# Two rebuilds in the first layer of a four-layer kernel: the first attention in one part with its loads, and the experts with four weight buffers

## What was changed

The block of loads goes; its work stands at the head of the first attention's block, all on SyncE's queue: gates and the four small weights of the attention, then the pieces, then the weights of the slot part (on buffers that the layer owns, as `k.g_wv`). A piece's rounds wait for that piece. The products have the weight stationary, widened with zeros to 32 columns, and the turned rows moving, so that four tiles fill the four quarters of the partitions; a third product of the same form brings 1/std to the same layout. ScalarE copies two of the results out, VectorE makes the scaled query, and the Gram matrix gets two products each round. After the sweep come the slot part's small products (moved here unchanged from `before` of `gather_slots`, where they and their waits are gone), and 16 transposes that bring the keys back to natural layout. In the experts there are four buffers for each weight, refilled when the expert that used them is done; the norm's gain and bias come in one transfer each; normalising goes by quarters, with the transposes of the slots ahead of those of the normalised ones; the last bias joins the add of each expert. The loops of the experts are unrolled.

```diff
@@ -258,44 +258,7 @@
...
-            for q in range(PIECES):
-                rows = slice(q * TILES // PIECES, (q + 1) * TILES // PIECES)
-                b = slice(q * B // PIECES, (q + 1) * B // PIECES)
-                for dst, src in ((k.c, io["ctx_1024"]), (k.x, io["x"])):
-                    sp.dma_start(dst[:, rows, :], src[b].rearrange("(t b) s d -> (b s) t d", b=2))\
-                        .then_inc(k.piece_in[q].sem, 16)
...
+                sp.dma_start(k.gate_in[:, 0:4], row_on_all(io["g_xattn"], 4)).then_inc(gates_in.sem, 16)
+                sp.dma_start(k.gate_in[:, 4:8], row_on_all(io["g_ffn"], 4)).then_inc(gates_in.sem, 16)
+                sp.dma_start(wq[:, :], io["L0_xattn_Wq"]).then_inc(loaded.sem, 16)
+                sp.dma_start(bq[:, :], row_on_all(io["L0_xattn_bq"], C8)).then_inc(loaded.sem, 16)
+                sp.dma_start(wout[:, :, :], io["L0_xattn_Wout"].rearrange("(c t) d -> t c d", t=S)).then_inc(loaded.sem, 16)
+                sp.dma_start(bout[:, :], row_on_all(io["L0_xattn_bout"], D)).then_inc(loaded.sem, 16)
+                for q in range(PIECES):
+                    rows = slice(q * TILES // PIECES, (q + 1) * TILES // PIECES)
+                    b = slice(q * B // PIECES, (q + 1) * B // PIECES)
+                    for dst, src in ((k.c, io["ctx_1024"]), (k.x, io["x"])):
+                        sp.dma_start(dst[:, rows, :], src[b].rearrange("(t b) s d -> (b s) t d", b=2))\
+                            .then_inc(k.piece_in[q].sem, 16)
...
+                sp.dma_start(g_bo[:, :], row_on_all(io[n + "d_bo"], D)).then_inc(slot_loaded.sem, 16)
+                sp.dma_start(slot[:, :], bass.AP(tensor=io[n + "slot_query"].tensor, offset=0,
+                                                 ap=[[0, NB], [D, SL], [1, D]])).then_inc(slot_loaded.sem, 16)
...
+                for r in range(ROUNDS):
+                    part = slice(r * T, (r + 1) * T)
+                    g.wait_ge(*moments.now(r))
+                    g.tensor_tensor(ve[:, part], mv[:, part, 1], k.eps[:, 0:T], ALU.add).then_inc(eps_added.sem, 1)
+                    g.wait_ge(*eps_added.now(r))
+                    g.tensor_tensor(rs[:, part], ve[:, part], k.minus_half[:, 0:T], ALU.pow).then_inc(rstd.sem, 1)
+                    if r == 0:
                         g.tensor_copy(spread[:, :, :, :], k.ident[:, :].rearrange("p (t c) -> p t c", t=32)
                                       .unsqueeze(2).broadcast_to([P, 32, 16, 4])).then_inc(spread_made.sem, 1)
...
             def _(a):
...
+                def evict(r):
+                    out = kq_banks[r % 2]
+                    a.wait_ge(*multiplied.now(r))
+                    if r >= 2:
+                        a.wait_ge(*q_scaled.now(r - 2))
+                    a.activation(rs_on_8[r % 2][:, :], out[:, 2 * P:3 * P], ACT.Identity).then_inc(rs_copied.sem, 1)
+                    a.activation(kT8[:, r, :], out[:, 0:P], ACT.Identity).then_inc(k_copied.sem, 1)
+
+                a.wait_ge(*gates_in.now(0))
+                a.activation(k.gate[:, :], k.gate_in[:, :], ACT.Tanh).then_inc(gated.sem, 1)
                 for r in range(ROUNDS):
                     a.wait_ge(*c_turned.now(r))
                     a.activation(k.cT[:, r * RT:(r + 1) * RT], c_banks[r % 2][:, :], ACT.Identity).then_inc(c_copied.sem, 1)
@@ -410,6 +421,12 @@
                         a.wait_ge(*multiplied.now(r - 2))
                     a.wait_ge(*x_turned.now(r))
                     a.activation(xT[r % 2][:, :], x_banks[r % 2][:, :], ACT.Identity).then_inc(x_copied.sem, 1)
+                    if r:
+                        evict(r - 1)
+                evict(ROUNDS - 1)
+                a.wait_ge(*slot_pe.now(0, 4))
+                a.activation(k.g_eff[:, :, :], kq_banks[1][:, 0:2 * P].rearrange("p (g c) -> p g c", g=2), ACT.Identity)\
+                    .then_inc(w_eff_ready.sem, 1)
...
+                def scale(r):
+                    v.wait_ge(*rs_copied.now(r))
+                    v.wait_ge(*k_copied.now(r))
+                    if r >= 2:
+                        v.wait_ge(*gram_steps.now(r - 2))
+                    v.tensor_tensor(qT8[r % 2][:, :], kq_banks[r % 2][:, P:2 * P], rs_on_8[r % 2][:, :], ALU.mult)\
+                        .then_inc(q_scaled.sem, 1)
...
                 for r in range(ROUNDS):
-                    statistics(r)
-                    if r >= 4 and r % 4 == 1:
-                        natural(r // 4 - 1)
-                    if r >= 4 and r % 4 == 3:
-                        gram(r // 4 - 1)
-                natural(Q4 - 1)
-                gram(Q4 - 1)
-                v.wait_ge(*gram_steps.now(0))
+                    if r + 2 < ROUNDS:
+                        statistics(r + 2)
+                    scale(r)
+                v.wait_ge(*gram_steps.now(ROUNDS - 1))
                 v.tensor_copy(g_sb[0:S, :], g_bank[0:S, 0:S]).then_inc(g_copied.sem, 1)
...
+                for q in range(4):
+                    v.wait_ge(*nat_turned.now(0, q + 1))
+                    v.tensor_tensor(nat[:, 16 * q:16 * q + 16, :],
+                                    wide_banks[q][:, :].rearrange("p (n c) -> p n c", c=PAD)[:, :, 0:C8],
+                                    bq[:, :].unsqueeze(1).broadcast_to([P, 16, C8]), ALU.add).then_inc(nat_ready.sem, 1)
...
                 def products(r):
-                    q = r // 4
-                    if r % 4 == 0 and q >= 2:
-                        pe.wait_ge(*nat_ready.now(0, 2 * q - 2))
-                        pe.wait_ge(*nat_steps.now(0, q - 1))
+                    out = kq_banks[r % 2]
+                    if r >= 2:
+                        pe.wait_ge(*k_copied.now(r - 2))
+                        pe.wait_ge(*q_scaled.now(r - 2))
                     pe.wait_ge(*c_copied.now(r))
                     for t in range(T):
-                        col = tile(r % 4, t) * C8
-                        pe.matmul(kq_banks[q % 2][:, col:col + C8], k.cT[:, tile(r, t) * P:(tile(r, t) + 1) * P], wq[:, :],
+                        part = slice(PAD * t, PAD * t + PAD)
+                        pe.matmul(out[part, 0:P], wq_pad[:, :], k.cT[:, tile(r, t) * P:(tile(r, t) + 1) * P],
                                   start=True, stop=True)
                     pe.wait_ge(*x_copied.now(r))
                     for t in range(T):
-                        col = P + tile(r % 4, t) * C8
-                        last = pe.matmul(kq_banks[q % 2][:, col:col + C8], xT[r % 2][:, t * P:(t + 1) * P], wq_c[:, :],
-                                         start=True, stop=True)
+                        part = slice(PAD * t, PAD * t + PAD)
+                        pe.matmul(out[part, P:2 * P], wq_c[:, :], xT[r % 2][:, t * P:(t + 1) * P], start=True, stop=True)
+                    pe.wait_ge(*rstd.now(r))
+                    for t in range(T):
+                        part = slice(PAD * t, PAD * t + PAD)
+                        last = pe.matmul(out[part, 2 * P:3 * P], rs[:, tile(r, t):tile(r, t) + 1].broadcast_to([P, PAD]),
+                                         k.ident[:, :], start=True, stop=True)
                     last.then_inc(multiplied.sem, 1)
 
...
+                def gram(r):
+                    pe.wait_ge(*k_copied.now(r))
+                    pe.wait_ge(*q_scaled.now(r))
                     for b in range(2):
                         cols = slice(b * S, (b + 1) * S)
-                        last = pe.matmul(g_bank[0:S, 0:S], gt[:, 1, cols], gt[:, 0, cols],
-                                         start=(q + b == 0), stop=(q == Q4 - 1 and b == 1))
+                        last = pe.matmul(g_bank[0:S, 0:S], qT8[r % 2][:, cols], kT8[:, r, cols],
+                                         start=(r + b == 0), stop=(r == ROUNDS - 1 and b == 1))
                     last.then_inc(gram_steps.sem, 1)
...
                     if r % 2 == 0:
                         pe.wait_ge(*k.piece_in[r // 2].now(0))
                     turn(r, k.c, c_banks, c_copied, c_turned)
                     turn(r, k.x, x_banks, x_copied, x_turned)
+                    if r == 0:
+                        pe.wait_ge(*centred.now(0))
                     if r:
                         products(r - 1)
-                    if r >= 4 and r % 4 == 2:
-                        turn_naturals(r // 4 - 1)
-                    if r >= 8 and r % 4 == 0:
-                        gram(r // 4 - 2)
+                    if r >= 2:
+                        gram(r - 2)
                 products(ROUNDS - 1)
-                gram(Q4 - 2)
-                turn_naturals(Q4 - 1)
-                gram(Q4 - 1)
+                gram(ROUNDS - 2)
+                gram(ROUNDS - 1)
+
+                pe.wait_ge(*slot_loaded.now(0))
...
+                for q in range(4):
+                    for n in range(4):
+                        last = pe.transpose(wide_banks[q][:, n * P:(n + 1) * P], kT8[:, 4 * q + n, :], k.ident[:, :])
+                    last.then_inc(nat_turned.sem, 1)
...
```

(129 more changed lines are left out.)

262 lines of the change are left out of this document (97 added, 165 removed).

## The program it belongs to

```python
# layer 0, attention by correlation over lags
q = layernorm(x) @ Wq + bq                 # [B, S, 8]
kk = ctx @ Wq + bq                         # the same weight for keys and values
corr[lag] = mean over batch, channel, s of q[(s + lag) % 64] * kk[s]
take the 11 largest lags, softmax of their values, mix rolled kk by them
x = x + tanh(g_xattn[0]) * (mixed_on_16_heads @ Wout + bout)

# layer 0, slots and experts, with z = layernorm(x)
s   = mha(slot_query, z, z; d_Wq, d_Wk, d_Wv, d_Wo)      # 16 slots per batch
h   = layernorm(s; e_ln_g, e_ln_b)
for e in range(16):                                     # one slot each
    u = silu(h[:, e] @ W1[e] + b1[e]);  g = silu(h[:, e] @ Wg[e] + bg[e])
    s[:, e] += (u * g) @ W2[e] + b2[e]
x = x + tanh(g_ffn[0]) * mha(z, s, s; c_...)
```

## The kernel as it stood

| what | before |
|---|---|
| median of 2 runs | 2452.11 us (2451.95 to 2452.27) |
| profiled execution | 2449.99 us |
| its span | 2448.3 us |
| TensorE matmul busy | 1894.6 us (77%) |
| VectorE / ScalarE / GpSimd busy | 1311.9 / 1034.3 / 454.7 us |
| rate of the input load, 10 to 20 us of the span | 290 GB/s |
| eight transposes of 128 columns in the first sweep, from 40.22 us and from 48.71 us | 1.07 us at the upper clock, 1.95 at the lower |
| first sweep: VectorE statistics, ScalarE evictions of a round | 0.84 + 0.38, 0.60 + 0.60 us |

### One profiled run, no edit

How to read it: one execution, slowest core, us unless ns; L and a number is a source line. 1 busy time by engine, 2 the same in 40 slices (tenths; PEclk the granted TensorE clock), 3 DMA queues, 4 the chain that set the end, 5 groups by cost and what they waited for, 6 DMA issues and landing times. The chain is left out here.

```text
span 2448.3 us, 48363 instructions
## 1 busy us (share of the span) xinstructions
PE 1894.6 (77%) x17608; PEld 1322.3 (54%) x17608; DVE 1311.9 (54%) x2958; ACT 1034.3 (42%) x1535; POOL 454.7 (19%) x583
## 2 busy tenths in 40 slices
PE   4958756667578777768599999999347987999997
PEld 4845544555344444433355555555236884666665
DVE  1258743344388999966265565555795622222220
ACT  1126522344366666645245454544234602333332
POOL 1112100222101011023122222221353421011110
PEclk8579978799789999989699999999556978999998
DMA  5000033000100000000333323332000001000002
GB/s 140 1 8 1 1 103 113 1 0 0 24 2 1 0 0 0 1 6 0 95 79 86 85 82 81 83 83 57 3 0 7 2 5 25 0 0 0 0 0 69
DMA packets 146661, 76.03 MB, mean 31 GB/s; under 512 B 94672, under 2 KB 133345, under 8 KB 146561
## 3 DMA queue, kind: packets, MB, share of 16 engines
q1 hardware_dynamic: 145984, 74.53, 11.6%
q10 hardware_dynamic: 576, 0.14, 0.0%
HBM read 44.98 MB, written 29.65 MB: 30 GB/s over the span
## 5 line engine op out<-in xcount | busy, mean ns | idle before, releaser
L1988 PEld LDWEIGHTS l3f_out<-l3f_w,l3f_hid 128*128 128x128 f32 x1536 | 196.6, 192 | 76.5 <-issue 76.5
L1931 ACT ACTIVATE l3f_hid<-l3f_hidden,l3f_b 128x512 f32<-128x512 f32 x192 | 132.0, 688 | 216.3 <-PE l3f_hidden L1978 216.3
L1988 PE MATMUL l3f_out<-l3f_w,l3f_hid 128*128 128x128 f32 x1536 | 197.3, 275 | 0.0
L1881 DVE SCALAR_TENSOR_TENSOR all_x<-l3f_out,all_gate,all_x 128x512 f32 (+1 forms) x16 | 12.0, 750 | 295.5 <-PE l3f_out L1988 295.5
L2507 PE MATMUL l2x_ctx<-all_cT,l2x_w_k 128*128 (+1 forms) x1024 | 132.9, 284 | 1.4 <-ACT l2x_kA L2430 1.1
L1978 PE MATMUL l3f_hidden<-l3f_ze,l3f_w 128*128 128x512 f32 x256 | 131.0, 594 | 0.0
L2301 POOL TENSOR_TENSOR l2x_pos<-l2x_pos,l2x_barred 128x512 f32<-128x512 f32 x64 | 83.1, 1298 | 255.9 <-DMA l2x_pos<-score_by_offset 177.2
L2507 PEld LDWEIGHTS l2x_ctx<-all_cT,l2x_w_k 128*128 128x128 f32 x1024 | 120.7, 194 | 14.8 <-issue 12.3
L2520 PE MATMUL l2x_ctx<-l2x_w_v,l2x_cT 128*64 128x512 f32 x512 | 124.0, 605 | 2.3 <-ACT l2x_kA L2430 1.5
L2430 ACT ACTIVATE l2x_kA<-l2x_ctx 128x1024 f32<-128x1024 f32 x64 | 65.6, 1025 | 138.2 <-PE l2x_ctx L2507 138.2
L1632 ACT ACTIVATE l1x_pT<-l1x_pt 128x1024 f32<-128x1024 f32 x64 | 65.6, 1024 | 137.1 <-PE l1x_pt L1718 137.1
(11 more groups left out here) (432 smaller groups left out, 4378.0 us busy)
## 6 DMA issues: line engine op xcount, KB each, us to landing
score_by_offset<-l2x_offset_term SPq DMA_DIRECT2D x64, 380.0 KB, 2.3
l2x_pos<-score_by_offset SPq DMA_DIRECT2D x256, 64.0 KB, 2.1
l0e_w<-in_L_ffn_e_W_dram SPq DMA_DIRECT2D x32, 256.0 KB, 2.9
all_c<-in_ctx_dram SPq DMA_DIRECT2D x8, 512.0 KB, 7.3
all_x<-in_x_dram SPq DMA_DIRECT2D x8, 512.0 KB, 7.3
l0e_wg<-in_L_ffn_e_Wg_dram SPq DMA_DIRECT2D x16, 256.0 KB, 3.6
out_dram<-all_x SPq DMA_DIRECT2D x4, 1024.0 KB, 9.3
l3f_w<-in_L_ffn_w_dram SPq DMA_DIRECT2D x4, 256.0 KB
```

Source lines behind the costliest of these rows:

```text
L1931: a.activation(hid[n % HB][:, :], hidden_banks[n % HB][:, :], func, bias=b1[:, e, c:c + 1]).then_inc(activated.sem, 1)
L1988: last = pe.matmul(out_bank[p][:, t * D:(t + 1) * D], hid[o % HB][:, t * P:(t + 1) * P], w2[order[e]][:, c, :], start=(o == 0 and t == 0), ...
```

## Timing with the edit

The edit saved 4.8% of the run time.

| | before | after |
|---|---|---|
| median of 2 runs | 2452.11 us (2451.95 to 2452.27) | 2335.38 us (2335.11 to 2335.65) |
| span of the profiled execution | 2448.3 us | 2333.9 us |
| mean granted clock over the span | 0.875 | 0.896 |
| first transposes of the first sweep start | 35.07 us | 11.82 us |
| Gram matrix copied, the sweep's end | 117.92 us | 49.20 us |

The ratio is 0.9524, 95% interval 0.9483 to 0.9565: 117 us less. The table says at once where most of it came from. At the sweep's end the changed kernel is 68.7 us ahead, at the first transfer after the experts 104.9 us. What comes on top of these 104.9 us came in stages that no line of the diff touches. The profiled execution of the kernel before, at 2449.99 us, was 2.1 us faster than the median of its two runs, so the traces account for 114.4 of the 117 us.

The account below looks back on a forecast made before the run. The prediction took the kernel, where changed, as bound in turn by input loads, TensorE and the expert loop. Savings of 63 + 6.6 + 2 + 6 + 26 = 104 us gave 2348 us, range 2322 to 2380.

Parts of the forecast that it names:

- The first sweep: First attention: rounds start per input piece, products turned round; sweep ends at 55 us (43 full clock, 76 half), saving 63 us.
- The slot preparation: Slot part's small products move into the wait for the small transfer, no longer holding TensorE from 160.4 to 167.0: 6.6 us saved.
- The block boundary: One block boundary less, as the block of loads goes: about 2 us saved.
- The part ahead of the expert loop: Two norm loads instead of 16, normalising by quarters beside transposes; first expert product at about 330 not 335.75: 6 us saved.
- The expert loop: Four buffers bring each expert from 4.43 us, more where weights are late, to 3.1: 26 us saved over 16.

## Afterwards

### Why the prediction was right, and the steps in it that were not

The forecast was 2348 us with a range from 2322 to 2380 us; measured were 2335.38 us. Up to the first transfer after the experts its sum was 104 us and the traces show 104.9 us. The main cause of the faster time is the first sweep, which ended at 49.2 us instead of 117.9 us: 68.7 of the 117 us. The largest part of that is TensorE's clock, granted at 1.00 in place of 0.50 once the products have 128 moving columns: 34.7 us.

- **The first sweep, forecast 63 us, measured 68.7 us, and near it partly by luck.** The forecast put the end of the sweep at 43 us with the upper clock and at 76 us with the lower, and took 55 us, a value between the two. The upper clock was granted, with a round every 2.19 us where 2.2 us had been said, and yet the sweep ended at 49.2 us and not at 43 us. The first transposes start at 11.82 us, sixteen rounds of 2.19 us make 35 us, and what is left of the last round takes 2.3 us more; the forecast's two ends would have needed a start between 6 and 8 us (43 less 35.2 us, 76 less 70.4 us). So a clock put between its levels and an end that came 6 us too early partly cancelled. That the rounds take 4.4 us at the lower clock no run here shows. The 68.7 us have three parts, the first two shown by a run each, the third as what is left. With the loads joined to the old sweep it took 82.8 us as before and ended 23.1 us earlier. With the loads ahead and the old products widened to 128 moving columns, at the same number of instructions, the granted clock went from 0.50 to 1.00 and the sweep took 48.2 us instead of 82.9 us: 34.7 us by the clock alone. From there to the 37.4 us of the changed kernel it is 10.8 us, which are left to the new form itself: products in four column groups at 0.40 us for eight instructions where the widened ones took 1.06 us at the same clock, and no turning back of them in between.
- **What held the clock down** was not in the forecast, which left it open. TensorE had no idle time in the old sweep, 10.00 of each 10 us up to 110 us, and its clock was 0.50 (1.2 GHz); with the same instructions made wider, just as full, it was 1.00 (2.4 GHz). The windows of the kernel before where it fell (TensorE, weight loads, VectorE, ScalarE, GpSimd, granted clock, DMA share, GB/s):

```profile
40.00:50.00 10.00, 10.00 (x58) 10.00 (x58) 2.75 (x20) 2.45 (x5) 4.99 (x3) 0.60 0.01 2
50.00:60.00 10.00, 10.00 (x50) 10.00 (x49) 3.08 (x19) 2.37 (x5) 2.75 (x2) 0.50 0.00 0
```

  By the Trainium skill, "TensorE: Matmul & The Clock Gate", section "What's actually happening", the clock follows how busy TensorE has recently been, and a sustained busy stretch releases it. By busy time in the profile's rows the old sweep would by that rule have had the upper clock. The trace differs: it was at the lower one from near 42 us to its end, and the measurement decides. The profile models where a matmul ends, so its busy time does not say how much of the array was at work. What in the old products held the clock down, beyond their narrow moving operand, no run here shows.
- **The granted clock of the first rounds** has to be read with care in both kernels. The windows say 1.00 from the start, but four transposes took 1.06 to 1.12 us at first (before 35.07 to 37.69 us, changed 11.82 to 13.58 us), as they do at the lower clock, and 0.60 to 0.66 us from 40.22 us and from 16.14 us on. So the changed kernel had the upper clock from about 15 us to the end of its sweep, not from its first instruction.
- **The slot preparation, forecast 6.6 us, measured 7.6 us,** as the lead grew from 67.5 us at the first statistics of the slot part (155.24 against 87.74 us) to 75.1 us at the first transposes. It was right that these transposes wait for the normalised rows alone; the extra 1 us is that they start with the first of the four normalised tiles, 0.64 us after ScalarE begins, where the forecast had them start after the fourth. The small transfer through DRAM, within which the preparation now stands, came back 1.4 us later than before; why is open.
- **The block boundary, forecast 2 us,** can't be told apart in the traces from the earlier start of the sweep.
- **The part ahead of the expert loop, forecast 6 us, measured 5.6 us,** for two reasons together, fewer small transfers and normalising by quarters, which no run separates. Before, the sixteen small norm loads did not hold VectorE: it began to multiply by the norm's gain at 322.12 us, 0.1 us after its normalising had ended at 322.02 us. They held TensorE, whose first product of the stage waited until 319.88 us for the bias loads that stood behind them in the queue, 9.8 us after the first statistics; in the changed kernel it is 4.0 us (239.83 us).
- **The expert loop, forecast 26 us, measured 25.0 us, for a reason that the forecast had only half.** It put the loop at 3.1 us an expert "with four buffers"; measured were 2.97 us on average. From the 4.43 us of an expert before, that makes 21 us over 16 experts; the other 5 us it put on late weights without a number, and the average of 4.64 us before bears that out. With four buffers kept and VectorE's add alone put back behind the product of the same expert, an expert took 4.2 us and the kernel 2354.6 us, and from the experts' first product to the first transfer after them it took 71.6 us, where the changed kernel took 53.1 us and the kernel before 78.1 us. So 18.5 of the 25 us come from the order of VectorE's steps, and 6.5 us from all else in that stage (the buffers, the unrolled loop, the last bias joined to the add), which no run separates. The old loop, unchanged, took 80.4 and 82.2 us in the two kernels that changed the first sweep alone, and the new one 52.3 us in the changed kernel with the loads ahead of its sweep, so these sizes hold to some 4 us. With two buffers, each refilled in one go after the down products, an expert took 9.5 us and the kernel 2435.5 us, since TensorE's next product waits for weights ahead of the one that is ready. This is the price of that refill and not of two buffers: the kernel before has two, refills the up weights earlier, and took 4.64 us.
- **The stages after the experts' block, forecast 0 us, measured 9.5 us of the profiled span.** This step was missing. The lead grew by 5.8 us in layer 2's attention, which no line of the diff touches, and by 4.6 us in layer 3's feed-forward, and fell by 1.2 us in between. In the first of these the work is the same and the clock is not, as the windows of its first 80 us show, of before and then of after:

```profile
1190.00:1230.00 40.00, 27.87 (x164) 13.19 (x166) 11.12 (x41) 11.06 (x14) 9.34 (x13) 0.66 0.45 95
1230.00:1270.00 40.00, 38.42 (x318) 22.05 (x316) 25.58 (x54) 20.31 (x28) 11.07 (x11) 1.00 0.32 88
```

```profile
1085.00:1125.00 40.00, 28.06 (x208) 14.51 (x208) 15.45 (x49) 14.28 (x18) 12.26 (x15) 0.87 0.48 110
1125.00:1165.00 40.00, 38.69 (x332) 22.76 (x330) 25.82 (x55) 20.53 (x27) 9.84 (x9) 1.00 0.31 84
```

  The granted clock was 0.66 before and 0.87 after in the first 40 us, and 1.00 in both from there; the stage took 529.5 us before and 523.8 us after. It took 529.6 us with the loads joined to the old sweep, 525.1 us with the old sweep widened, and 523.8 us in the other three kernels, whatever the time at which they came to it. The granted clock of its first 40 us, counted from the mask transfer, was 0.66, 0.83 and 0.87 in them, so the longer the stage, the lower that clock. Why it gets one or the other is open, as each is from one profiled execution. The kernel before alone ranged from 2441.4 to 2456.6 us over 8 runs on one chip, more than these 9.5 us, so they are not counted as a gain of the change.

### What to carry to other kernels

A TensorE that is busy without a gap may still be at half its clock: look at the granted clock of the stretch, and where it is 0.50, see whether a product with few moving columns and a full weight load can be turned round, with the small operand stationary. Where a loop's engines wait in a circle, see whether the first engine has to wait for the last one in the same iteration before adding buffers: here putting that wait off was worth 18.5 us and all else in the loop 6.5 us. And look at what each refill waits for: with two buffers, a refill of all weights after the down products cost some 98 us of the loop (151.5 against 53.1 us). Loads can stand beside the first stage if its rounds need only their own piece; that was worth the whole earlier start here, 23 to 26 us, with no loss in the sweep.

### What the runs showed of the hardware that was not expected

- Sixteen times the moving columns made the same eight instructions faster, 1.06 us in place of 1.71 to 1.85 us, through the granted clock; in the 2 us in which the narrow ones had the upper clock, eight of them took 1.00 us.
- The clock followed the products and not the load: with the old products it fell to 0.50 while the input still came in at 289 GB/s, and with the new ones it stayed at 1.00 at 293 GB/s.
- Unchanged code took 523.8 to 529.6 us in one stage, the longer the lower the clock granted in its first 40 us (0.87 and 0.66).
